# Shorter load and fewer dependent steps for the edge tables, with a new order of all instructions

**Profile.** How to read it: one execution, slowest core, us unless ns; L and a number is a source line. 1 busy time by engine, 2 the same in 40 slices (tenths; PEclk the granted TensorE clock), 3 DMA queues, 4 the chain that set the end, 5 groups by cost and what they waited for, 6 DMA issues and landing times.

```text
span 449.1 us, 8551 instructions; the slowest of 8 cores (442.0 to 449.1 us)
## 1 busy us (share of the span) xinstructions
PE 407.6 (91%) x1936; PEld 321.9 (72%) x1936; DVE 334.0 (74%) x858; ACT 317.7 (71%) x634; POOL 201.9 (45%) x188
## 2 busy tenths in 40 slices
PE   2668999999999987889799989999999999799997
PEld 1537777788888766767487666888888877578785
DVE  2476998898687746766747648988989897777964
ACT  2358977896786766878467666677867664589983
POOL 2683847464422311502432331373586768322753
PEclk9887999999999998999959999999999999999999
DMA  6980310021100191000200002124521110020501
GB/s 120 337 309 2 115 34 18 1 95 36 38 0 2 69 329 72 2 0 3 93 0 2 2 0 99 47 72 142 177 79 54 49 48 0 2 95 27 156 9 47
DMA packets 11790, 31.26 MB, mean 70 GB/s; under 512 B 1824, under 2 KB 2464, under 8 KB 10080
## 3 DMA queue, kind: packets, MB, share of 16 engines
q1 hardware_dynamic: 11744, 30.73, 21.3%
HBM read 30.07 MB, written 0.66 MB: 68 GB/s over the span
## 4 chain that ended last, share of the span: by engine, by line
PE 75%; DVE 6%; ACT 6%; issue 5%; POOL 4%; DMA 2%; DVEq 0%; SPq 0%; POOLq 0%; ACTq 0%
PE group_psum L957 9%; PE group_psum L1189 9%; PE group_psum L1186 9%; PE group_psum L1187 9%; PE group_psum L961 9%; PE group_psum L958 8%; DMA mid_early<-in_ends 2%; PE group_psum L1442 2%; PE group_psum L2046 2%; PE group_psum L736 2%; PE group_psum L568 2%; PE group_psum L986 2%; ACT group_work L538 2%; PE group_psum L1459 2%; POOL group_rstd L547 1%
## 5 line engine op out<-in xcount | busy, mean ns | idle before, releaser
L1143 POOL TENSOR_TENSOR group_hid_low<-group_work,group_hid_high 128x512 fp32r<-128x512 f32 x88 | 123.5, 1410 | 142.3 <-ACT group_hid_high L1126 142.2
L1126 ACT ACTIVATE group_hid_high<-group_work 128x512 fp32r<-128x512 f32 x176 | 106.4, 626 | 20.9 <-DVE group_work L1113 15.8
L1076 ACT ACTIVATE group_psum<-group_psum,constants 128x512 f32<-128x512 f32 x80 | 52.2, 655 | 24.3 <-PE group_psum L961 24.0
L957 PE MATMUL group_psum<-tokens_high,big_high 128*128 128x512 f32 x128 | 53.2, 416 | 1.1 <-ACT group_work L1076 0.9
L1186 PE MATMUL group_psum<-group_hid_high,big_high 128*128 128x512 f32 x128 | 51.9, 405 | 0.0
L961 PE MATMUL group_psum<-tokens_low,big_high 128*128 128x512 f32 x128 | 51.3, 400 | 0.0
L958 PE MATMUL group_psum<-tokens_high,big_low 128*128 128x512 f32 x128 | 50.9, 398 | 0.0
L1189 PE MATMUL group_psum<-group_hid_low,big_high 128*128 128x512 f32 x128 | 50.8, 397 | 0.0
L1187 PE MATMUL group_psum<-group_hid_high,big_low 128*128 128x512 f32 x128 | 50.5, 395 | 0.0
L1141 DVE SCALAR_TENSOR_TENSOR group_hid_low<-group_work,group_hid_high 128x512 fp32r<-128x512 f32 x56 | 45.6, 818 | 1.2 <-ACT group_hid_high L1126 1.0
L1113 DVE TENSOR_TENSOR group_work<-group_psum,small_high 128x512 f32<-128x512 f32 x40 | 27.3, 685 | 14.4 <-ACT group_psum L1076 12.8
(11 more groups left out here) (276 smaller groups left out, 946.4 us busy)
## 6 DMA issues: line engine op xcount, KB each, us to landing
big_raw<-in_experts SPq DMA_DIRECT2D x8, 1024.0 KB, 15.4
small_raw<-group_rows SPq DMA_DIRECT2D x27, 256.0 KB, 3.5
small_high<-group_rows SPq DMA_DIRECT2D x27, 256.0 KB, 3.3
mid_raw<-in_lstm SPq DMA_DIRECT2D x2, 1024.0 KB, 21.6
mid_raw<-in_experts SPq DMA_DIRECT2D x2, 1024.0 KB, 5.8
small_raw<-in_experts SPq DMA_DIRECT2D x1, 1024.0 KB, 6.4
constants<-in_constants SPq DMA_DIRECT2D x1, 972.5 KB, 11.8
x_all<-in_x SPq DMA_DIRECT2D x2, 256.0 KB, 7.8
```

Of the source, the lines that this page charges most:

```text
L957: pe.matmul(bank, w.high[:, mix.first(k)], high_x, start=True, stop=False)
L1076: act.activation(mix.raw_hidden(k), mix.product(k), mix.layer.act, bias=mix.bias(k)).then_inc(mix.hid_ready, 1)
L1126: act.activation(mix.halves(k)[0], mix.hidden(k), ACT.Relu if mix.rectified[k] else ACT.Copy).then_inc(mix.high_ready, 1)
L1143: return engine.tensor_tensor(low, mix.hidden(k), high.bitcast(F32), ALU.subtract)
```

**Starting point.**

| | before |
|---|---|
| median of 3 runs | 451.43 us (449.51 to 451.74) |
| the profiled execution | 450.63 us; span of its slowest core 449.1 us |
| spans of the 8 cores | 442.0 to 449.1 us |
| busy, share of the span | PE 91%, PEld 72%, DVE 74%, ACT 71%, POOL 45% |
| chain that ended last | PE 75%, DVE 6%, ACT 6%, issue 5%, POOL 4%, DMA 2% |

**Computes.**

```python
def reference(x, adj, ...):
    x = x + _L0_gnn_ref(_layernorm(x, axis=-1), adj, ...)     # attention over adj
    x = x + _L0_ffn_ref(_layernorm(x, axis=-1), ...)          # 8 experts, hidden 512, top 2
    x = x + _L1_gnn_ref(_layernorm(x, axis=-1), adj, ...)     # two graph convolutions, LSTMs over 1 to 4 rows
    x = x + _L1_ffn_ref(_layernorm(x, axis=-1), ...)          # 8 experts, hidden 128
    x = x + _L2_gnn_ref(_layernorm(x, axis=-1), ..., adj, L2_gnn_src, L2_gnn_dst)
    x = x + _L2_ffn_ref(_layernorm(x, axis=-1), ...)          # 16 experts, hidden 256
    x = x + _L3_gnn_ref(_layernorm(x, axis=-1), ..., adj, ...)
    x = x + _L3_ffn_ref(_layernorm(x, axis=-1), ...)          # 8 experts, hidden 256
    return x

def _L2_gnn_ref(H, W_lin, W_val, a, W_out, A0, src, dst):     # src, dst: the ends of 256 edges
    ...
    Qs = Xq[:, src]
    Kt = Xq[:, dst]
    e = jnp.einsum('behd,hd->beh', jax.nn.leaky_relu(Qs + Kt, LRELU_SLOPE), a)
    e = e + jnp.log(A0[src, dst] + EPS)[None, :, None]
    e_t = e.transpose(1, 0, 2)
    m = jax.ops.segment_max(e_t, src, num_segments=n)
    ex = jnp.exp(e_t - m[src])
    denom = jax.ops.segment_sum(ex, src, num_segments=n)
    attn = ex / denom[src]
    Vt = Xv[:, dst].transpose(1, 0, 2, 3)
    Y = jax.ops.segment_sum(attn[..., None] * Vt, src, num_segments=n)
    ...
```

**Change tried.** The row copy of the ends holds only the 256 sources instead of 512 values; it and the column copy lie side by side in one buffer. The scaling of the source row and its sum with the edge numbers are no longer two GpSimd operations but one VectorE operation in tick 3. Two of the column keys' operations come before the wait for the ends. The four one-column memsets move from tick 8 to tick 0. Fourteen of the GpSimd operations no longer wait for their own end before the next is issued. PRODUCTS has 66 products in all, where it had 75, and TURNS is another order of the same ticks; the strings are cut here.

```diff
--- before.py
+++ after.py
@@ -1645,9 +1645,9 @@
         self.log_adj = table("log_adj", [P, EDGES])
 
         self.heads = table("heads", [P, GB * (ROWS + HEADS)])
-        self.ends_row, self.ends_column = work[2][:, :].bitcast(I32), work[6][:, 0:2 * ET].bitcast(I32)
-        self.src_row, self.column = work[5][:, 0:EDGES], work[6][:, 2 * ET:4 * ET]
-        self.key_col = table("key_col", [P, ET])
+        self.ends = work[2][:, 0:2 * ET + EDGES].bitcast(I32)
+        self.src_row, self.column = work[5][:, 0:EDGES], work[6][:, 0:2 * ET]
+        self.key_col, self.spaced = table("key_col", [P, ET]), table("spaced", [P, ET])
         self.column_r = chip.sb("edge_column_r", [P, 2 * ET], F32R)
         self.rank = table("rank", [P, ET])
         halves = lambda buf: buf[:, :].rearrange("p (t n) -> p t n", t=ET)
@@ -1680,6 +1680,8 @@
                                    ALU.mult))
         if t == 3:
             dve.wait_ge(self.made, self.KEYED)
+            link(dve.scalar_tensor_tensor(out=self.key_all, in0=self.src_row, scalar=float(EDGES), in1=chip.const("numbers"),
+                                          op0=ALU.mult, op1=ALU.add))
             for e in range(ET):
                 link(dve.tensor_scalar(self.below[:, e, :], self.key_all, self.key_col[:, e:e + 1], None, ALU.is_lt))
             link(dve.reduce_sum(self.rank[:, :], self.below, AX.X))
@@ -1695,48 +1697,48 @@
                 .then_inc(self.adj_sums.taken, 1)
 
 
-    RANKED = 5
-    KEYED, PERMUTED, COMPARED, MADE = 8, 10, 12, 19
+    RANKED = 6
+    KEYED, PERMUTED, COMPARED, MADE = 11, 13, 15, 18
 
     def pool(self, pool, t):
         chip = self.chip
         numbers, own = chip.const("numbers"), chip.const("own")
 
-        def make(op):
+        def make(op, wait=True):
 
             op.then_inc(self.made, 1)
             self.makes += 1
-            pool.wait_ge(self.made, self.makes)
+            if wait:
+                pool.wait_ge(self.made, self.makes)
 
         if t == 0:
+            for end, value in ((0, 0.0), (EDGES, FAR)):
+                make(pool.memset(self.barred[:, end:end + 1], value), wait=False)
+                make(pool.memset(self.kept[:, end:end + 1], 0.0), wait=False)
+        if t == 1:
+            pool.wait_ge(chip.setup.constants_loaded, 16)
+            for e in range(ET):
+                make(pool.tensor_scalar(self.key_col[:, e:e + 1], own, float(e * P), None, ALU.add), wait=False)
             pool.wait_ge(self.loaded, 32)
-            pool.wait_ge(chip.setup.constants_loaded, 16)
-            make(pool.tensor_copy(self.column, self.ends_column))
-            make(pool.tensor_copy(self.column_r[:, :], self.column))
-            make(pool.tensor_copy(self.src_row, self.ends_row[:, 0:EDGES]))
-        if t == 1:
-            for e in range(ET):
-                make(pool.tensor_scalar(self.key_col[:, e:e + 1], self.column[:, e:e + 1], float(EDGES), own, ALU.mult, ALU.add))
-            make(pool.tensor_scalar(self.key_col[:, 1:ET], self.key_col[:, 1:ET], float(P), None, ALU.add))
-            make(pool.tensor_scalar(self.src_row, self.src_row, float(EDGES), None, ALU.mult))
-            make(pool.tensor_tensor(self.key_all, self.src_row, numbers, ALU.add))
+            make(pool.tensor_copy(self.column, self.ends[:, 0:2 * ET]))
+            make(pool.tensor_copy(self.column_r[:, :], self.column), wait=False)
+            make(pool.tensor_copy(self.src_row, self.ends[:, 2 * ET:]), wait=False)
+            make(pool.tensor_scalar(self.spaced[:, :], self.column[:, 0:ET], float(EDGES), None, ALU.mult))
+            make(pool.tensor_tensor(self.key_col[:, :], self.key_col[:, :], self.spaced[:, :], ALU.add))
         if t == 4:
             pool.wait_ge(self.step, self.RANKED)
             for e in range(ET):
-                make(pool.tensor_scalar(self.perm[:, e, :], numbers, self.rank[:, e:e + 1], None, ALU.is_equal))
+                make(pool.tensor_scalar(self.perm[:, e, :], numbers, self.rank[:, e:e + 1], None, ALU.is_equal), wait=False)
         if t == 7:
             self.sorted.wait_taken(pool)
-            make(pool.tensor_scalar(self.at_src, self.sorted_ends[:, 0, :], own, None, ALU.is_equal))
-            make(pool.tensor_scalar(self.at_dst, self.sorted_ends[:, 1, :], own, None, ALU.is_equal))
+            make(pool.tensor_scalar(self.at_src, self.sorted_ends[:, 0, :], own, None, ALU.is_equal), wait=False)
+            make(pool.tensor_scalar(self.at_dst, self.sorted_ends[:, 1, :], own, None, ALU.is_equal), wait=False)
         if t == 8:
-            for end, value in ((0, 0.0), (EDGES, FAR)):
-                make(pool.memset(self.barred[:, end:end + 1], value))
-                make(pool.memset(self.kept[:, end:end + 1], 0.0))
             make(pool.tensor_tensor(self.change, self.sorted_ends[:, 0, 0:EDGES - 1], self.sorted_ends[:, 0, 1:EDGES],
                                     ALU.subtract))
         if t == 9:
-            make(pool.tensor_scalar(self.barred[:, 1:EDGES], self.change, 0.0, FAR, ALU.is_lt, ALU.mult))
-            make(pool.tensor_scalar(self.kept[:, 1:EDGES], self.change, 0.0, None, ALU.is_ge))
+            make(pool.tensor_scalar(self.barred[:, 1:EDGES], self.change, 0.0, FAR, ALU.is_lt, ALU.mult), wait=False)
+            make(pool.tensor_scalar(self.kept[:, 1:EDGES], self.change, 0.0, None, ALU.is_ge), wait=False)
 
     def act(self, act, t):
         if t == 6:
@@ -2054,26 +2056,26 @@
-PRODUCTS = (21, 5, 7, 4, 15, 11, 8, 4)
-
-
-TURNS = ("[AAAA[^II>^^^I^I`>AAAA>>>I>A^IIAI>>AIAI>AI^AA^BI>IBAA>`^_IAAA>^^]A_>_A>>>_AB>^_>_A^>A__Q>AAAB_QAO>OA"
...
+PRODUCTS = (13, 9, 4, 6, 11, 10, 10, 3)
+
+
+TURNS = ("[AAAAI[^A^I^^^>I>AAIIAI>IIIAA^AA>>^I>IA>BA>I`_B>A^>IA_>A^I^AAA_A^_BA^]`^A__A_A__AABAQAO^>`AQ]AOA_>Q>"
...
@@ -2204,9 +2206,10 @@
                     .then_inc(setup.earliest_loaded, 16)
                 sp.dma_start(chip.constants[:, N_EARLIEST:N_FIRST], ins["constants"][:, N_EARLIEST:N_FIRST])\
                     .then_inc(setup.constants_loaded, 16)
-                sp.dma_start(tables.ends_column, ins["ends"].rearrange("o (n p) -> p (o n)", p=P),
+                sp.dma_start(tables.ends[:, 0:2 * ET], ins["ends"].rearrange("o (n p) -> p (o n)", p=P),
                              allow_slow_non_contiguous=True).then_inc(tables.loaded, 16)
-                sp.dma_start(tables.ends_row, ins["ends"].to_broadcast([P, 2 * EDGES])).then_inc(tables.loaded, 16)
+                sp.dma_start(tables.ends[:, 2 * ET:], ins["ends"][:, 0:EDGES].to_broadcast([P, EDGES]))\
+                    .then_inc(tables.loaded, 16)
                 sp.dma_start(chip.constants[:, N_FIRST:], ins["constants"][:, N_FIRST:])\
                     .then_inc(layer_one.others_loaded, 16)
                 sp.dma_start(chip.group(1), ins["x"][:, COLS:2 * COLS]).then_inc(x_loaded[1], 16)
```

More of the change, by code:

```diff
@@ new lines @@
+PRODUCTS = (13, 9, 4, 6, 11, 10, 10, 3)
+TURNS = ("[AAAAI[^A^I^^^>I>AAIIAI>IIIAA^AA>>^I>IA>BA>I`_B>A^>IA_>A^I^AAA_A^_BA^]`^A__A_A__AABAQAO^>`AQ]AOA_>Q>"
+         "BAP_NBQNOONMBMLRQQN_BKLMBKOM_RNMNQQLKL{RNOKML]MQLNMBQOLNLMKKNQBQK{LMNKLORNQQMBMKO{KNNBRLQ{QMMKONLKNL"
+         "BQQ`NLOKK`QMNLB_MLQBMOK]NBRLMNQKB_MQNKLOBLKQRNMLBBNMKMLQOKQMNLNLKQQRB{OMBLBKM_NKNBQMLMZBBOBB_ZQKNXQX"
+         "LBMKOBNBMNKQLLN{QBOKZLaMLaMXKZNLYKWWWMXVKLUKWZKVJZUWaVTJXZTU`WZJVVTXUTWUVUZCWCTVZCW`UTVaXUVZTWZCXWCV"
+         "UUTCZVWTZWTCVUaV{UXTCWUC{TVZWZXCVTZWUUZCXV`{TCWWTCCVZUZWVaaCUTVZUXTCWZTUCCTWCXZVCUWTVZWCZCCUCCXVWZVV"
+         "TCaWUUZCXTWTVUVWCZZTXUCTWUVCWVZCCZVCCUXCWZVUTT`CUCCWXUCWTVTCTVUCUTTCCCSSSDC@CD?CDC@CCD?DCCDCDCC?{DDC"
+         "C?DDDC{DCDCDC?CCCCDDC?>?CD}DC?>??D}D{CCDDDD{>>CDCCDD{>}CDiCiCCDCDDDDDCgCDigDDDgCiDDgCDDhiifDhDDef@hD"
+         "DfDDghdecDDdfcDheDfDdghDDefdeciDgiDdDeDh}@cDfdDDghcefcDdDecDDdcDb?}Dbb>>>>>>>E>D?EED??DDEDqEDDqDEEDo"
+         "@}DEDDqo}EopnE?Epqn}`oqmpEn?mlEpmq?knoEpnmolkqplqnklpEomEomnElpmlEnEkkklml}kkjE}EjjFE?}>FE?FE??F?>>?"
+         "FE?E?EEF>?EFEEF@EE?yEEywFwEE}yFEzzzyFw~ExvvFuxtuvuFF|wFyvtvystsswuyFtF?uvFuvutFyswvsFyzutsz}yzvFywzu"
+         "vyutsFvtFwtustyvyFuFswsvtvyFytuusvFswytvtusFyzFzwFusvty}vFyFtF7@vsFF7uw5FzyuuzszFF858tsvytt7wusvsF65"
+         "yv}44u7yt837tv2536wu4871~u44sy281zsv35472t337251y24}33714u7w5132vty4vs472zytsu17z8uswv482335vy1~u}uv"
+         "74233ytwut814177sts5432~1v2y753122u4t3118y27wt428v~7t4sv5u41t`us37s2473352s1~t3724s2sr188478r32r1547"
+         "31375r1r147342732254311477r43251G4>>G38231742718517G4722G4323GG12`51GG3~G2432~GG1G11G1>00G>00>G>00G>"
+         "G?GH)G>H?GG>)??>GHHHHGGHHH*G&&(H)H)H&&%)&~>)%H$(#*$%#!H%&$H%!H$*%#)H#)!&H$$H<H<##*H!%!H!&:H)$H<%#&:!"
+         "H);%/:<<$&*)/;=:.%&*-#<)$:=/%.,!:.///)<<-&,%.&=):*#.$-:.!,/==<%#&/--.)<$,::!,//%-.$<,&-:<)#=.-#-,!,/"
+         ":<,.%$.-:!$/.#<&#,-=/,<:/-.$,:-%.#</!$:/.-,!#,!!.--,9,+9+9+",)
```

**Predicted.** In the first 30 us no engine is full; a chain through the ends' transfer and GpSimd's tables into layer 0's attention sets the end. Softmax 1.3 and norm 1.2 make 2.5 us, plus 1 us for order: 448.0 us, range 444.0 to 451.8.

**Effect.** Run time went down by 1.2%.

The changed kernel takes 445.34 us (median of 4 runs, the fastest 444.42), beside 451.56 us for the kernel before (median of 4). The ratio is 0.9881, 95% interval 0.9833 to 0.9929; by the ratio that is 5.4 us less. Some runs of either kernel and of the experiments had one die, or both, at a lower clock and lie up to 43 us higher; the ratios leave them out.

A forecast was written before the change was run, and what follows sets the result against it.

The forecast's parts named there:

- Keys ready 2.3 us sooner after the landing: Edge tables at the start: with two key steps ahead of the landing and fewer waits, keys ready about 2.3 us sooner.
- The landing 0.5 to 1 us sooner: Row copy of the ends at the start: half the bytes may bring its landing forward by 0.5 to 1 us.
- At most 1.3 us at the softmax: Layer 0 attention: softmax starts at 17.98 behind the rank, scores done at 16.64, so at most 1.3 us come back.
- 1.2 us at the norm behind GpSimd's last table operation: Routing norm: variance ready at 27.50, taken up by GpSimd at 28.71; this 1.2 us should go too.
- TensorE's stream moves forward as a block: Work behind the start: TensorE at the limit, 39.22 busy us of 40, so the saving reaches the end.
- 1 us from the new order: Start of the kernel: the new order may place the tables' ticks better beside the attention, for 1 us.
- The fear that the new order would set waits ahead of ready work: Later layers: some fifteen waits of a few tenths of a microsecond would make 455 us; slower by over 0.5%: chance 0.10.

**Why the prediction came out as it did.**

**The main cause.** The shorter way from the landing of the edges' ends (the sources and targets of the 256 edges) to their rank in the sorted order is what brings most of the gain. In the mean of the cores it took 5.25 us from the first cast to the rank's sum, and takes 2.94 now. Two kernels that have the new order and the long copy and differ in the table code alone show it by itself: with the old table code the kernel took 450.79 us, ratio 0.9988 to the kernel before, with the new one 446.06 us, ratio 0.9902. That is 3.9 us, clear of the intervals, and the first expert product came 4.0 us sooner. In the order of before, the new table code together with the short copy took 447.5 us, ratio 0.9942: the first expert product came 2.9 us sooner, and the 407.3 us from there to the last product were those of before (407.4). Which of the changes in the table code (the two operations that became one on VectorE, the key steps ahead of the landing, the dropped waits, the moved memsets) brings how much was not taken apart.

The new order brings nothing on the old table code (0.9988, interval 0.9962 to 1.0013), and 0.4% to 0.6% on top of the new one (0.9881, and 0.9902 with the long copy, against 0.9942), where the intervals overlap. The traces show why the two depend on each other. The new order has attention's first scores ready at 12.3 us in the mean, where they were ready at 15.1, but the softmax stands behind the rank: with the old table code it started 5.1 us behind its scores, with the new one and the long copy 2.7 us.

**Keys ready 2.3 us sooner after the landing,** because one VectorE step replaces two on GpSimd and two steps go ahead of the landing. Right: 5.25 less 2.94 is 2.31 us. The trace shows the step on VectorE at 0.43 us, where 0.4 was estimated, in place of 0.87 and 0.73 us on GpSimd. The Trainium skill, "GPSIMD Engine Reference", section "Elementwise — side-by-side cycle accounting", puts a two-input add on GpSimd at 1.96 times VectorE's time; here it is 0.73 against 0.43 us, with VectorE doing the scaling in the same pass, a ratio of 1.7, which agrees in direction.

**The landing 0.5 to 1 us sooner** with half the bytes. Half right. Over eight profiled executions it is 0.6 us sooner in the mean (five with the short copy, three with the long one), but in the changed kernel's own it was 0.3 us later (10.98 against 10.70), and with only the copy shortened the kernel's ratio was 0.9981 with an interval that holds 1. The Trainium skill, "DMA: Bandwidth & Descriptors", section "Anatomy of one DMA — SWDGE (gpsimd) path", splits a transfer issued by GpSimd into a fixed 2 us and a part that goes with the bytes; by its rate the 128 KB left out would be an estimated 0.3 us, and the whole copy of 256 KB an estimated 2.6 us. The trace agrees that most of the time stays when the bytes are halved, but not in size: this copy, issued by SyncE among the other loads of the start, took 8.72 us on core 7, and that decides.

**At most 1.3 us at the softmax,** because its scores were done only at 16.64 us and it started at 17.98. This step failed: the two lines do not belong together. Attention runs as two pairs of graphs, and the product at 15.70 makes the scores of the second pair, which VectorE takes up at 18.93. Those that the softmax at 17.98 reads come from the product before it. The kernel before, core 7 (start us, us, instruction):

```profile
13.99 1.06 PE L616 MATMUL group_psum<-group_work 128*128 128x128 f32 x4
...
18.93 0.41 DVE L658 TENSOR_TENSOR group_work<-group_psum,constants 128x256 f32<-128x256 f32 x1
```

and the same core with the new table code and short copy in the order of before:

```profile
13.54 1.06 PE L616 MATMUL group_psum<-group_work 128*128 128x128 f32 x4
...
15.25 1.06 PE L616 MATMUL group_psum<-group_work 128*128 128x128 f32 x4
...
16.42 0.42 DVE L658 TENSOR_TENSOR group_work<-group_psum,constants 128x256 f32<-128x256 f32 x1 [0.88 <-PE group_psum L616]
```

Here the first softmax starts at 14.71, 0.11 us behind the first product's end, and the second one 0.11 us behind the second's. So on core 7 of the kernel before, the scores had stood ready for 2.9 us (from 15.05) and 2.3 us (from 16.64), and not for 1.3. Nor does one core speak for all: on four cores that slack was 2.9 to 4.1 us, on the four where the ends landed first only 0.1 to 0.4. The mean gain with the new table code and the short copy was 1.9 us (16.88 to 15.01), in an execution whose ends landed 0.9 us sooner, and the latest core's first expert product moved from 36.4 to 32.6. That 1.3 us lies near the mean of the slack, 1.8 us, is luck: a core with much slack was read with a pair of lines that makes it look small.

**1.2 us at the norm behind GpSimd's last table operation.** Right as to the wait. From the variance to the norm's power it took 0.8 us in the mean of the cores, and 1.2 us on four of them, core 7 among these; with the new table code it takes 0.1 to 0.2 us. After the whole change GpSimd idles 1.67 us before the norm's power on core 7. In the full change this did not come out on top of the softmax's gain. Attention's last product came at 22.66 in the mean, before at 22.63, although its softmax had started 2.0 us sooner. In the new order ScalarE makes the copy of the sorted edges, which waits for the rank, ahead of the softmax's exponentials. With the order of before and the new table code the product came at 20.80.

**TensorE's stream moves forward as a block** behind the start. Right for the table code: with it and the short copy in the order of before, the first expert product came 2.9 us sooner and the rest took the same within 0.1 us in the mean.

**1 us from the new order,** by a better place of the tables' ticks beside the attention. By the traces the net is of that size (last product at 437.69 in the mean, against 438.76 with the new table code in the order of before), but not where it was placed. Against that kernel the order costs 1.0 us up to the first expert product, wins 4.5 us from there to the last routing transposes (371.9 to 367.4) and gives back 2.4 us in the last mixture (35.4 to 37.8). The other two traces in the new order have the same pattern: 367.3 and 368.7 us for the middle and 37.2 and 37.4 us for the end. Timed, the order's part looks larger, 0.4% to 0.6% or 1.8 to 2.8 us, but the intervals overlap, and the lower of these two is set against a kernel with the short copy. The new order comes with nine fewer warm-up products; eight of them are at the first place, in the start, so behind it there is one fewer, of 0.23 us, and they are not what wins the 4.5 us. Which of the many moved instructions does was not isolated and stays open. The fear that the new order would set waits ahead of ready work came true in the start, with ScalarE's copy. A wait of size in the last mixture is of another kind. After the change, core 7 waits there like this (the chain of waits, start us, us, what):

```profile
403.44 3.15 DMA group_rows<-group_work
...
406.81 5.25 DMA small_high<-group_rows
...
412.15 0.70 DVE group_work L1113
...
412.99 0.48 PE group_psum L957
413.47 0.43 PE group_psum L958
...
416.87 0.23 PE group_psum L957
```

In the last mixture VectorE scales by rows of weights that go out to memory (3.15 us) and come back spread over the partitions (5.25 us). After the change it stood idle for 2.31 us until they were there, and TensorE for 2.06 us. On the eight cores TensorE's wait at this place was 0.4 to 3.1 us after the change; with the new table code in the order of before it was 0.2 us on seven cores and 0.8 us on one.

The detour through memory itself became longer. SyncE's issues on this core, after the change and then with the order of before:

```profile
403.44 0.28 SPq L1034 DMA_DIRECT2D group_rows<-group_work  x1
403.81 0.35 SPq L1044 DMA_DIRECT2D small_raw<-group_rows  x1
406.81 0.79 SPq L1044 DMA_DIRECT2D small_high<-group_rows  x2
```

```profile
404.86 0.28 SPq L1034 DMA_DIRECT2D group_rows<-group_work  x1
406.61 2.32 SPq L1044 DMA_DIRECT2D small_high<-group_rows  x4
```

After the change the first read of the stored rows goes out 3.37 us behind the store, where it was 1.75 us, and then takes 5.25 us, where it took 3.28. From the issue of the store to the landed row it is 8.6 us in place of 5.0. VectorE was free at 409.84, and with 5.0 us the row would have been there at an estimated 408.5, so on this core the longer detour makes up the whole wait. The other cores and kernels agree. TensorE's wait is about what the detour takes beyond 6 to 6.5 us, in either order: 0.8 us for 6.8 us on the slowest core with the order of before, and after the change 0.4 us for 6.9 us and 3.1 us for 9.6 us. So the new order did not bring the use nearer to the data; the detour took 5.3 to 5.4 us in the mean of the cores in the three kernels wholly in the order of before, and 7.5 to 8.2 us in the three in the new one.

What makes it longer was not tested and stays open. In the new order a read of 256 KB for another row goes out 0.4 us behind the store. It does not by itself lengthen the store: in a kernel with the new table code, whose first 102 ticks are in the order of before and all others in the new one, it goes out there too, and the next read still follows at 1.7 to 1.8 us (but then takes 6.6 to 7.9 us); with the first 100 ticks new and the others in the order of before there is no such read, and the next one follows at 2.5 to 3.4 us.

The stretches around the wait on core 7 (stretch, busy us of PE, PEld, DVE, ACT, POOL with instructions, granted clock, DMA share, GB/s), after:

```profile
405.00:410.00 5.00, 5.00 (x23) 4.07 (x22) 4.46 (x7) 5.00 (x11) 1.72 (x2) 1.00 0.30 90
410.00:415.00 5.00, 2.94 (x11) 2.03 (x10) 2.85 (x5) 2.72 (x5) 0.88 (x1) 0.83 0.90 231
415.00:420.00 5.00, 5.00 (x20) 4.01 (x19) 2.39 (x5) 4.22 (x9) 3.71 (x3) 0.83 0.20 47
420.00:425.00 5.00, 5.00 (x23) 4.06 (x22) 3.00 (x5) 3.74 (x7) 2.58 (x3) 1.00 0.15 52
```

and on the same core with the new table code in the order of before:

```profile
405.00:410.00 5.00, 5.00 (x23) 3.92 (x23) 4.38 (x7) 4.99 (x10) 1.89 (x2) 1.00 0.31 112
410.00:415.00 5.00, 4.83 (x21) 3.65 (x20) 5.00 (x9) 4.69 (x9) 2.66 (x3) 1.00 0.58 201
415.00:420.00 5.00, 5.00 (x23) 4.04 (x22) 4.02 (x6) 4.79 (x10) 5.00 (x4) 1.00 0.15 58
```

**The sum.** 448.0 us was forecast, 2.5 us less for the tables and 1 us less for the order; 5.4 us less was measured, 4.4 in the second measurement with the long copy. Direction and main cause hold. For the tables 2.6 us were measured in the order of before (together with the short copy), beside 2.5 forecast; that this fits so well is in part luck, as the 1.3 us in it rests on a misread pair of lines. The term that was sized too small is that of the order: not 1 us, but 1.8 to 2.8 by the timed runs as they stand (the traces have 1.1), and no gain shows without the new table code. The forecast treated the two as separate terms of a sum; the runs show 0.1% for the order on the old table code and 0.9% for the table code in the new order.

**What to carry to other kernels.**

Before a slack is read from two lines of a timeline, check that the one reads what the other wrote: here two pairs of graphs run the same lines of code, and the wrong pair gave 1.3 us in place of 2.9. Where a load lands at a time that differs from core to core by microseconds, read the slack on several cores; here it went from 0.1 to 4.1 us. A delay that is cut ahead of the steady part came through to the end nearly whole (2.9 us sooner at the first expert product, 3.0 us at the last product, 2.6 us in time), so a chain of short dependent operations behind a load is worth cutting even if its engine is idle most of the time.

Two changes can be worth more together than apart: the new order gave nothing while the tables held up the softmax. A new order is to be judged by stretches: here it won 4.5 us in the middle and lost 1.0 us at the start, where ScalarE's copy stands ahead of work that is ready, and 2.4 us at the end, where a detour through memory that VectorE waits for took 2 to 3 us longer in the mean of the cores. A longer wait for a transfer need not mean that its user was moved up; compare the transfer's own length first.

**What the runs showed of the hardware.**

The row copy of the ends, issued at 2.9 us on every core, landed between 8.3 and 13.8 us over eight profiled executions: between 8.5 and 13.2 us with the short copy and between 8.3 and 13.8 us with the long one. The cores of one execution lie up to 5.4 us apart, the means of the kernels 1.5 us (9.8 to 11.3 us by the first cast).

The detour of the last mixture (a store of 16 KB, then a read of 256 KB that spreads a row of it over the partitions) took 4.8 to 6.8 us on the cores of the three kernels wholly in the order of before, and 6.4 to 9.7 us in the three in the new order, with transfers of the same sizes.

TensorE's stall of 2.06 us in the last mixture was followed by a granted clock of half speed (1.2 of 2.4 GHz): products of 0.43 us from 413.5 to 416.9, and 0.23 us behind that. In the windows above this is the 0.83 on either side of 415. On the 8 products that ran at half speed this cost 1.6 us (8 times 0.43 less 0.23), not much less than the stall. It is no rule in these traces: of the eight cores two fell there (stalls of 2.1 and 3.1 us), and one with 2.3 us kept its full clock. In the trace with the long copy two cores fell too, behind stalls of 2.2 and 2.5 us.
